# A fused FFN–attention–FFN block on one core: early gathers, moved head merges, tiled logits and one Newton round fewer

### What does this kernel compute?

```python
x = x + 0.5 * ffn(layernorm(x))       # 8 experts, one chosen per token
x = x + attention(layernorm(x))       # 16 heads of 16, 4 key/value groups, causal
x = x + 0.5 * ffn(layernorm(x))       # the same weights again

def ffn(h):                           # h: 2048 tokens x 256
    route = sigmoid(h @ router_w)     # 2048 x 8
    e, p = argmax(route), max(route)  # one expert per token
    return p * ((silu(h @ gate_w[e]) * (h @ up_w[e])) @ down_w[e])   # 256 -> 512 -> 256

def attention(h):                     # per batch, per head
    q, k, v = h @ Wq + bq, h @ Wk + bk, h @ Wv + bv
    return softmax(where(causal, q @ k.T / 4, -inf)) @ v
```

### Which lines change?

- `LATE` goes from 25 to 24: route scale, choice, values, ranks and slots each stand one step earlier. `slots` on DVE (now step 29) stands ahead of everything else of its step.
- The round of Newton steps for batch 5, which POOL did in steps 27 to 29, goes; its tiles join the last round, on DVE (`of_round` covers three batches).
- The gathers of the second pass's tiles 0 and 1 move on POOL from behind the last masks to step 29, between the masks of step 30 and those of step 31. Their buffer `xg` now lies where the queries of batch 6 were. The other three gathers stay behind the masks of step 31.
- The heads of a pair: PE's transposes stand in the even step ahead of the scores' second part, DVE's three instructions in that same even step.
- The logits are multiplied with the router's 8 columns as weights and the tokens moving, in four column groups of the array (L674), copied by ACT, and turned and summed by one more matmul (L688), placed after V(n). The last batch's logits stay as they were.
- The nine filler matmuls go. The first tile's transposes (into bank 1) stand ahead of the last pair's heads; the last batch's transposes stand between the gate and the up matmuls of tile 0. ACT loads the Silu table at the start of step 31.
- The statistics of the round for batch 4 stand in g = 1 of batch 5 and not in g = 2.

```diff
-LATE = NH // 4 * B - 7
+LATE = NH // 4 * B - 8
-        xT, used = part(0, 2, C, P)
+        xg, used = part(0, XG, H)
+        xT, used = part(used, 2, C, P)
...
-        xg, used = part((QB - 1) * NH * S // 2, XG, H)
...
             if b == FINAL:
-                return a[:, B - 2:B]
+                return a[:, B - 3:B]
...
+        def logits_tiles(b, ps):
+            pe = nc.tensor
+            pe.wait_ge(s_xs[2], b + 1)
+            for c in range(C):
+                for t in range(TB):
+                    j = TB * c + t
+                    last = pe.matmul(ps[32 * j:32 * j + NE, 0:P], wrc[:, c, :], xnrT[:, c, t * P:(t + 1) * P],
+                                     start=True, stop=True, tile_position=(0, 32 * j))
+            last.then_inc(s_lt, 1)
+        def logits_tiles_copy(b, ps):
+            a = nc.scalar
+            a.wait_ge(s_lt, B + b + 1)
+            a.copy(xnrT[:, 0, 0:P], ps[:, 0:P]).then_inc(s_lc, 1)
+        def logits_tiles_pick(b, ps):
+            pe = nc.tensor
+            pe.wait_ge(s_lc, len(LOGIT_ROUNDS) + b + 1)
+            pe.matmul(ps[:, S:S + TB * NE], xnrT[:, 0, 0:P], cst("pick")[:, 0:TB * NE],
+                      start=True, stop=True).then_inc(s_lp[1], 1)
...
# ffn_pool
-            p.wait_ge(s_ia[l], 1)
-            if l == 1:
-                rows_written(p, 0)
-            for j in range(FIRST):
+            if l == 0:
+                p.wait_ge(s_ia[l], 1)
+            for j in range(EARLY_ROWS if l == 1 else 0, FIRST):
                 gather(l, j)
# ffn_gate_up
+                if l == 1 and j == 0 and m == 1:
+                    ln_transpose(2, B - 1, bank[4])
# ffn_pe, after the first tile's transposes
-                        ln_transpose(2, B - 1, bank[4])
+                        a_heads_pe(PAIRS * B - 1)
+                        pe.wait_ge(s_ls, B - 1)
# attention, TensorE
+                if n >= 2 and n % 2 == 0:
+                    pe.wait_ge(a_q32, min(b + (3, 4)[g > 0], B))
+                    a_heads_pe(n // 2 - 1)
                 if n + 1 < NG * B:
                     a_scores(n + 1, 1)
...
                 if g == 3 and b >= 1:
-                    logits(b - 1, bank[6])
+                    logits_tiles(b - 1, bank[6])
...
                 a_values(n)
+                if g == 3 and b >= 1:
+                    logits_tiles_pick(b - 1, bank[6])
...
-                if n >= 2 and n % 2 == 0:
-                    pe.wait_ge(a_q32, min(b + 4, B))
-                    a_heads_pe(n // 2 - 1)
...
-            a_heads_pe(PAIRS * B - 1)
-            pe.wait_ge(s_ls, B - 1)
-            warm(WARM_LAST, bank[2])
# attention, GpSimd
-                if LATE + 2 <= n < LATE + 5:
-                    round_newton(B - 2, seen, (n - LATE - 2,))
+                if n == LATE + 5:
+                    p.wait_ge(s_ia[1], 1)
+                    rows_written(p, 0)
+                    for j in range(EARLY_ROWS):
+                        gather(1, j)
# attention, ScalarE
+                if not more:
+                    a.activation(sil[0:1, 0, 0:1], bq_s[0:1, 0:1], ACT.Silu)
# attention, VectorE
-                pair = n >= 3 and n % 2 == 1
-                if pair:
-                    a_heads_sum(n // 2 - 1, seen)
+                pair = n >= 2 and n % 2 == 0
+                if n == LATE + 5:
+                    slots(1, 0, seen, bank[4][:, P:])
                 for c in chunks(n, 0):
                     a_max_dve(c)
                 if pair:
+                    a_heads_sum(n // 2 - 1, seen)
                     a_heads_div(n // 2 - 1, seen)
...
+            normalise(1, 0)
             a_heads_sum(PAIRS * B - 1, seen)
```

31 lines of the change are left out of this document (17 added, 14 removed).

### Where does the old version spend its time?

The page is one execution under the profiler, slowest core; times in us unless marked ns, Lnnn a source line. Parts: engine busy times, 40 slices in busy tenths (PEclk is TensorE's granted clock), DMA queues, the critical chain, the costliest instruction groups (busy, mean ns, idle before and its releaser), DMA issues.

```text
span 389.3 us, 8431 instructions
## 1 busy us (share of the span) xinstructions
PE 356.9 (92%) x3163; PEld 289.5 (74%) x3163; DVE 231.2 (59%) x707; ACT 143.2 (37%) x300; POOL 175.6 (45%) x295
## 2 busy tenths in 40 slices
PE   8599999999999797999999999798999999999980
PEld 4369999999966464666767666566699999999660
DVE  4988944322233788687785968679658974233220
ACT  3221111111110343697685767577442111111110
POOL 2041433476212334377777756477803334662221
PEclk9889999999999999999999999999999999999995
DMA  8969940259701647332714425100300101498000
GB/s 260 411 242 361 339 173 29 70 202 313 293 14 61 200 120 99 80 60 47 127 52 83 86 46 112 50 20 12 108 15 29 55 29 58 128 355 335 27 26 13
DMA packets 28003, 50.01 MB, mean 128 GB/s; under 512 B 4812, under 2 KB 21584, under 8 KB 26930
## 3 DMA queue, kind: packets, MB, share of 16 engines
q1 hardware_dynamic: 20082, 24.89, 23.2%
q0 software_dynamic: 4656, 21.83, 16.0%
q10 hardware_dynamic: 3216, 2.67, 2.6%
HBM read 34.88 MB, written 6.82 MB: 107 GB/s over the span
## 4 chain that ended last, share of the span: by engine, by line
PE 68%; DMA 6%; DVE 6%; POOL 4%; SPq 3%; issue 3%; ACT 2%; POOLq 0%; ACTq 0%
PE bank L1109 29%; PE bank L1135 14%; PE bank L1532 4%; PE bank L1582 3%; PE bank L1614 3%; PE bank L1359 2%; PE bank L1071 2%; DMA area<-x2d 2%; PE bank L1099 2%; PE bank L581 2%; DMA area<-JV 2%; POOL area L1601 2%; SPq L1476 2%; PE bank L1646 2%; DVE mxa L1549 2%
## 5 line engine op out<-in xcount | busy, mean ns | idle before, releaser
L1109 PEld LDWEIGHTS bank<-area,W 128*128 128x128 f32 x1024 | 118.9, 192 | 2.4 <-ACT area L1212 1.1
L1109 PE MATMUL bank<-area,W 128*128 128x128 f32 x1024 | 119.9, 275 | 0.2 <-ACT area L1212 0.2
L1291 DVE TENSOR_TENSOR area<-area,bank 128x512 f32<-128x512 f32 x34 | 23.4, 687 | 66.5 <-issue 46.1
L1135 PE MATMUL bank<-W,area 128*128 128x256 f32 x256 | 60.9, 381 | 0.0
L1592 ACT ACTIVATE area<-bank 128x512 f32<-128x512 f32 x96 | 53.0, 597 | 17.9 <-PE bank L1582 17.4
L1601 POOL TENSOR_SCALAR_AFFINE_SELECT area<-area 128x512 f32<-128x512 f32 x64 | 42.2, 668 | 33.5 <-ACT area L1592 33.1
L1549 DVE TENSOR_REDUCE mxa<-bank 128x2 f32<-128x512 f32 (+2 forms) x96 | 51.1, 549 | 9.8 <-PE bank L1536 8.7
L1223 ACT ACTIVATE area<-bank 128x512 f32<-128x512 f32 x34 | 20.3, 597 | 95.5 <-PE bank L1109 89.0
L1135 PEld LDWEIGHTS bank<-W,area 128*128 128x128 f32 x256 | 46.1, 190 | 5.8 <-issue 0.8
L956 POOL DMA_INDIRECT out<-area,sidx x17 | 17.1, 1005 | 57.3 <-DVE area L1276 55.1
L956 POOL DMA_INDIRECT x2d<-area,sidx x17 | 17.7, 1044 | 55.7 <-DVE area L1276 41.0
(11 more groups left out here) (210 smaller groups left out, 519.5 us busy)
## 6 DMA issues: line engine op xcount, KB each, us to landing
W<-wall SPq DMA_DIRECT2D x24, 512.0 KB, 7.1
area<-area SPq DMA_DIRECT2D x42, 128.0 KB, 3.9
area<-x SPq DMA_DIRECT2D x8, 256.0 KB, 5.3
area<-x2d SPq DMA_DIRECT2D x8, 256.0 KB, 5.1
rows<-area ACTq DMA_DIRECT2D x8, 256.0 KB, 2.7
area<-JV SPq DMA_DIRECT2D x40, 32.0 KB, 3.4
area<-area SPq DMA_DIRECT2D x12, 64.0 KB, 2.6
area<-x,gidx POOLq DMA_INDIRECT x18, 3.5
```

Source lines behind the costliest of these rows:

```text
L1109: last = pe.matmul(ps[:, i * P:(i + 1) * P], W[:, w:w + P], xT[:, j % 2, c, :], start=(c == 0), stop=(c == C - 1))
L1135: last = pe.matmul(y, hT[:, n % 2, i, :], W[:, bass.ds(off + at, H)] if mixed(n) else W[:, off + at:off + at + H], start=(i == 0), stop=(i ...
L1291: v.tensor_tensor(out, sil[:, n % 2, :], bank[2 + n % 2][:], ALU.mult).then_inc(f_h[l], 1)
```

### What were the times without the change?

| | us |
|---|---|
| median of 3 runs | 393.48 |
| the profiled execution | 391.04 |
| its span in the trace | 389.3 |
| PE / DVE / POOL / ACT busy | 356.9 / 231.2 / 175.6 / 143.2 |
| first pass, to about | 128 |
| attention with its start, to about | 280 |
| second pass | 280.4 to 378 |

### What happened to the run time?

New time over old: 0.9881, so faster.

Six executions of the changed kernel have a median of 387.21 us (385.82 to 391.40); six of the kernel before, on the same chip, 393.73 (391.74 to 394.21). The ratio on record is 0.9881, with a 95% interval of 0.9841 to 0.9922; it stands for 4.7 us, while the two medians are 6.5 apart. The forecast of 387.7 and the sign hold. Medians and ranges hold all executions; ratios leave out those more than 1.5% above the fastest of their kernel. The profiled execution took 389.66 (span 387.9), only 1.38 less than that of before, 391.04. So the two profiles show less than the medians, and the first thing to do is to cut them at the same points of the program.

What follows compares the result with a forecast made beforehand. It took TensorE (PE) as busy throughout the second pass and nearly the bound in the loop; 3.0 + 0.3 + 3.0 - 0.4 + 0.2 - 0.3 = 5.8 us off the 393.48 median gave 387.7, range 384.0 to 391.7.

Steps and rivals of the forecast that it cites:

- V(25) to the gates: From step 25's first value matmul to the second pass's first gate matmul: 18.2 us, 3.0 less than 21.16.
- The loop to step 20: Attention loop to the end of step 19: heads in even steps save 2.1 us, tiled logits 0.4.
- the even steps make DVE the bound: Rival, attention loop: uncovered heads work on DVE loses 8 us in all, result 396.6; chance 0.07.
- The stack in step 21: PE's wait for batch 7's stack: an issue delay of 1.5 us may stay away, booked as 0.5 gain.
- the rival on the clock: Rival, second pass: first 8 us of gate and up matmuls at clock 0.55 lose 3.6 us, 391.3; chance 0.07.
- The Newton rounds: End of the attention loop: step 24's moved round gains 0.3 us; batch 5's round, moved to DVE, costs nothing there.
- The moved round of step 24: Attention loop, step 24: moving this Newton round brings step 25's first value matmul forward by 0.3 us.
- The transposes of the batch: Second pass: the last batch's transposes, 0.44 us, stand among tile 0's matmuls; 0.4 taken off the gain.
- The tail is given back: Rival, before the second pass: late row numbers, long gathers, half the middle batches' gain leave 2.7 us, 390.8; chance 0.18.
- Slower by DVE: Rival, attention loop: heads in even steps make DVE the bound, result 396.6 us; chance 0.07.
- The clock falls: Rival, second pass: waits before the gates drop the clock to 0.55 for 8 us, losing 3.6, 391.3; chance 0.07.

Runs made afterwards that it cites:

- e1: The kernel before with only the heads of a pair moved to even steps: 392.54 us, ratio 0.9982.
- e5: The changed kernel with the untiled logits as before, without the extra copy and turning matmul: 392.01 us, ratio 0.9874.
- e7: The changed kernel with batch 7's key copies stacked from ACT's queue, the queries from SP's: 388.02 us, ratio 0.9868.
- e8: The changed kernel with one gather instead of two ahead of the last masks: 387.81 us, ratio 0.9854.
- e4: The changed kernel with the nine filler matmuls back ahead of the second pass: 390.00 us, ratio 0.9889.
- e2: The changed kernel with all five gathers of the second pass behind the last masks again: 391.72 us, ratio 0.9954.
- e6: The changed kernel with batch 5's Newton round back on POOL, in steps 26 to 28: 390.89 us, ratio 0.9943.
- e3: The changed kernel with fourteen filler matmuls instead of five ahead of the stack wait, in step 20: 388.21 us, ratio 0.9862.
- e9: The changed kernel with batch 7's keys stacked from ACT's queue and one gather instead of two ahead of the last masks: 385.59 us, ratio 0.9833.
- e10: The changed kernel with batch 7's keys stacked from ACT's queue and ten filler matmuls instead of five at the stack wait: 388.47 us, ratio 0.9901.
- the control: The changed kernel once more, unedited, measured beside the experiments: 389.34 us, ratio 0.9866.

### Why the prediction came out

The number came out with luck: the sum gave 385.2 for a profiled execution, and the two that were profiled took 389.66 and 388.91. The loop was right in sum and wrong in its split, the way from V(25) to the gates was 0.7 too short, the Newton round of batch 5 mattered where the sum gave it nothing, and the term for the stack was wrong in sign.

**The loop to step 20** was to give 2.1 for the heads and 0.4 for the logits, 2.5. Measured against the mean of seven profiles: 79.30 - 76.82 = 2.48. But it is made of other parts.

First, the cut. PE's transposes of a pair stand ahead of V(4) and of V(20) now, and stood behind them, so V(0) to V(4) holds two pairs instead of one: it grows from 13.65 to 14.43 in e1, and to 14.4 or more in every profile with the even pairs. 0.44 of that is the pair, the rest isn't explained. From V(4) to V(20), with eight pairs on either side, e1 takes 63.84 instead of 65.65. That is the 0.45 a batch of the working, from one profile.

Second, a batch without new waits gains more than was booked. V(8) to V(12) takes 16.58 before, 15.75 in e1 and e5, and 15.40 in e7 and e8: 0.83 a batch for the heads (booked 0.45, bound 0.74) and 0.35 for the logits (booked 0.1).

Third, new waits take a part of it back, and the sum had no term for them: on DMAs, 0.2 to 1.4 each, and of 0.74 on DVE's reduction, the latter in step 6 or 10 of six profiles (the changed kernel twice, e1 to e4), each time two steps behind a DMA wait of 0.45 to 0.92. This is the mechanism of the rival "the even steps make DVE the bound", once in a run instead of in every batch.

Of the logits' 0.35 a batch, 0.23 shows in their rows: before, the next matmul started 0.81 behind them, and now 0.34 and 0.24 behind the two pieces (in step 27, 265.46 to 265.80 and 266.91 to 267.15). The rest may be the wait of 0.23 ahead of L581 in steps 7, 11 and 15, which before, e1 and e5 show and no profile with tiled logits.

```profile
237.18 0.96 PE L663 MATMUL bank<-wrc,xnrT 128*128 128x8 f32 x8
237.99 0.33 PE L1532 MATMUL bank<-area 96*128 96x192 bf16 x2
```

```profile
265.46 0.41 PE L674 MATMUL bank<-xnrT,wrc 128*8 128x128 f32 x8
265.80 0.39 PE L1613 MATMUL bank<-area 97*128 97x256 bf16 x2
...
266.91 0.40 PE L688 MATMUL bank<-cf,xnrT 128*128 128x16 f32 x2
267.15 0.38 PE L1613 MATMUL bank<-area 97*128 97x256 bf16 x2
```

**The stack in step 21** was booked at +0.5, with bounds of 0 and 1.5. It cost instead: the wait was 2.65, not shorter, and the clock fell behind it. This is the step that failed most: the rival on the clock looked at V(31) and took the 2.13 us wait of the earlier trace rows, with a clock of 1.00 behind it, as evidence that such a wait does no harm. It was one execution. Of the nine profiles with a wait of over 2 us there (2.13 to 2.65), seven show V(21) to V(22) at 3.91 to 5.37, with a clock of 0.50 or 0.55 in one or more stretches of 2 us behind the wait (the changed kernel twice, e1, e2, e4, e5, e8); two, before and e6 (2.56), show 2.93 and 3.24 and a clock of 1.00. Of the four where the wait was at most 1.3 or filled (e3, e7, e9, e10), none does: 3.23 or 3.24. The Trainium skill, page "TensorE: Matmul & The Clock Gate", section "Loop structure matters more than you think", says that a long DMA wait between every matmul lets TensorE go cold. Seven of these nine profiles agree for a single wait of 2.2 to 2.65 us; the other two show that a wait of that length doesn't do so each time. 3.24 is also the price of step 21 with the clock up, 0.3 more than before: pair 10's heads stand in it now.

**The Newton rounds.** The moved round of step 24 was booked at 0.3; V(24) to V(25) takes 2.39 instead of 3.05. For batch 5's round "POOL has masks alone" was given nothing in the tail. e6 shows 1.5 there. The chain from V(25) took DVE's list as the limit whether POOL was free or not; with the Newton steps back, PE waits for masks in steps 28 and 29. So of the 2.22 gained between V(25) and the gates 1.5 would be lost without this edit. V(20) to V(25) with the clock up (e6, 17.57) is 0.67 under before, against 0.8 booked there for the stack and the moved round together; and 0.44 of the 0.67 is the pair of heads that stands ahead of V(20) now.

**V(25) to the gates** was to be 18.2 and is 18.94 in four profiles. Row numbers at + 12.13 (booked 12.0), two gathers, masks, V(31) at + 16.93 (booked 15.9). DVE's list was right, but it is not what the first gather waits for. "By then POOL has done the masks of step 30" was wrong: the last of them starts at 271.97, 0.32 behind the row numbers, after waiting for ACT's exponential, and the gather starts at 272.77, V(25) + 13.25. So the chain in front of the gathers runs over PE, ACT and POOL, and in e6, with POOL busier, the first gather starts at V(25) + 14.8 though the row numbers are there at + 12.4. A wait of 0.81 stands in that chain at 261.52: the heads' transposes want ACT's copy of the same step, and ACT has three exponentials (1.55, from 259.61) ahead of it; another of 0.43 follows at 272.26. The prediction named this kind of wait and gave it 0.3 for all pairs. No run takes the 0.81 away, so that V(31) would follow is argued.

From V(31) to the gates it is 2.01, where 2.3 was booked. That V(31) waits on POOL for two gathers, by 1 to 2 us, came as forecast (1.12), and e2 shows that the choice pays: 1.15 lost at V(31), 1.24 gained at the gates, all told. One gather instead of two does better by 0.38 (e8). No run moves the index chain (`LATE`) alone.

**The transposes of the batch** came as booked. They had stood in the 21.16 and are not in the 18.2, so the sum took 0.4 off the gain. Measured is + 0.59 behind the gates (111.20 against 110.61, and 111.1 to 111.2 in all profiles with the clock up there), or + 0.37 against e1 (110.83), whose second pass is that of before.

**The sum.** From V(0) on, the profile gives -2.20 + 0.97 - 2.22 + 0.59 = -2.86; the prediction said -5.8, and its first gates, near 274.8, came at 278.46 and 277.67. Without the fall of the clock in step 21 (4.69 instead of 3.24) it would be about -4.3. The ratios say 0.9881 and 0.9866, 4.7 and 5.3 us, with intervals from 3.1 to 7.3; the medians of the two measurements are 6.5 and 3.9 apart. That they show more than the profiles lies, as far as the table goes, in the profile of before: it is 2.7 us under its median, has the shortest piece up to V(0) (161.73; twelve others average 163.53) and a clock that didn't fall in step 21. How often before's clock falls there in other executions was not measured, so this part stays an argument. The longest pieces up to V(0) go with a lower clock in the projection's stretch, as the windows of e3 (V(0) at 164.74) and of the changed kernel (163.21) show; but the 161.73 of before is under all the others at a clock of 1.00 too, and that isn't explained:

```profile
130.00:140.00 10.00, 8.57 (x33) 5.16 (x32) 6.96 (x25) 4.33 (x9) 3.52 (x14) 0.83 0.63 184
```

```profile
130.00:140.00 10.00, 7.45 (x36) 4.44 (x36) 7.04 (x27) 4.36 (x9) 4.36 (x14) 1.00 0.72 218
```

**The rivals.** "The tail is given back" had the gathers at their long end; they took 1.11 and 0.98, as before. The prediction had the second one beside DVE at work; in fact DVE stands still from 274.18 to 276.37, so nothing here puts to the test what the Trainium skill's page "SBUF — State Buffer", section "SBUF: two separate sides", says of the shared port. "Slower by DVE" did not occur in sum: three of four batches are shorter, and the fourth has its wait of 0.74. "The clock falls" had the right mechanism at the wrong place, and e2 and e4 show that it can happen at its own place too.

### What carries over to other kernels?

Cut profiles at fixed points of the program before comparing them, and trust a term only in pieces that repeat; two single profiles here differed by 1.5 us before the change had begun. A wait that didn't cost the clock in one execution may cost it in the next: book it with a chance, and shorten it (here by sharing serial DMA issues between two queues) or fill it ahead of the wait, not behind. When instructions move across a point at which stages are cut, count them on both sides before a difference is put down to anything else. And when a list is said to set a moment, check that everything else in front of that moment is done by then.

### What did the runs show of the hardware?

The granted clock isn't a function of the schedule alone. Behind the same DMA wait of 2.1 to 2.65 us it fell to 0.50 or 0.55 in seven profiles and stayed at 1.00 in two; behind 2 us with PE busy for 0.51, up to V(31), it fell in e4 and stayed at 1.00 in the control. A fall cost 0.7 to 1.6 us in step 21 (V(21) to V(22) 3.91 to 4.83 in six profiles of the changed kernel and its variants, against 3.24) and 1.6 at the gates (e2).

DMA issues on SP's queue took 0.6 each, one after the other; twelve in a row needed 9.1 us on SP (234.37 to 243.47), with two groups of them 1.2 and 0.3 longer than that rate. Split over two queues, six needed 3.79 on SP, and ACT's took 0.56 to 0.67 each but one. That issue took 1.77, so the long issue isn't SP's own.
